# A two-layer graph network: how many of a step's eight tiles of edges the convolutions fetch by matrix products, two in place of three

## The chip, the cores and the metric

The kernel runs on one core of a Trainium2 chip. The core has five engines that run side by side: TensorE (PE, matrix products; the profile shows its weight loads apart, as PEld), VectorE (DVE), ScalarE (ACT), GpSimd (POOL) and SyncE (SP, which here only issues DMAs). They meet through semaphores. The metric is the device time of one execution in microseconds (us), the median of several; less is better.

## The reference, cut to what matters

A graph has 12,500 nodes with 16 features and 412,500 directed edges, sorted by destination. The reference runs a GCN of two convolutions, a residual layer norm, and then a message-passing network of an encoder, two blocks and a decoder, with a second residual layer norm. The part that the change touches is the convolution:

```python
def _gcn_conv(x, row, col, edge_w, W, b, num_nodes):
    ...
    norm = dis[r] * ew * dis[c]
    xw = x @ W.T
    msg = xw[r] * norm[:, None]
    out = jax.ops.segment_sum(msg, c, num_segments=num_nodes)
    return out + b
```

For each edge, the row of its source node is fetched (`xw[r]`), multiplied by the edge's weight, and added up at the edge's destination node. The kernel fetches rows of 16 numbers ahead of the weight matrix, since the matrix can be applied after the sum.

## The kernel before, in words

**Tiles and steps.** The edges are cut into tiles of 128. Eight tiles (`G = 8`) are a step, and 403 steps (`NIST`) go over all edges. `conv_loop` (L728) runs once per convolution, so there are 806 steps of it in an execution; its gathers read `xs_d` in the first convolution and `ys_d` in the second. `block_loop` (L917) then runs 403 steps for each of the two blocks of the message-passing network; it gathers all eight tiles of a step (L997), and it is not touched. Between the loops lie the node phases. Ahead of everything, `tables` and `weights` load and prepare what all stages use.

**Two ways to fetch the rows of a tile.** In the convolutions, the tiles of a step are split by a constant, `XP = 3`:

- `GA = G - XP` tiles, so five, get their rows by indirect DMAs. POOL issues one per tile (L782): it reads 128 indices from `ix` and brings 128 rows of 64 bytes from DRAM into `gt`.
- `XP` tiles, so three, get their rows from a copy of the node table that lies in on-chip memory, as matrix products. The nodes are cut in groups of `GL = 14`; `GN = 7` such groups lie on each partition. DVE compares, for each of the seven groups, the group number of each edge's source with the numbers that a partition holds (L822, seven instructions over `XP*128` columns, output `Oh`). PE multiplies each of these one-hots with the group's rows, held as three bf16 parts whose sum is the fp32 row (L899: `XP` tiles times 7 groups times 3 parts, so 63 products of 128x128 by 128x224 in a step). This leaves 14 rows of 16 numbers for each edge; DVE picks the right one of the 14 with a masked product (L799, one per tile) and a sum (L805).

**The rest of a step.** DVE multiplies all rows by the edge weights (L830, `R`), builds a one-hot of the destinations (L698), and ACT and DVE split the result in three bf16 parts (L859, L835, L873, L815). PE adds up by destination with eight products (L889), ACT copies the sums out (L864) and stores them (L869).

**What orders the work.** Every engine runs its own program over the steps, with stages set off from each other by constant offsets (`L_GA = 3`, `L_PRE = 4`, `L_LN = 5`, `L_SEG = 7`). The buffers set how far they can drift apart: eight `gt` and eight `ix`, so POOL may be up to eight steps ahead of DVE's weighting (waits on `v_ix` and `v_msr` at L778 and L779). At the start of its step DVE waits until the gathers of the item have landed that it will weight at the end of that step (L810). At the end of the loop, POOL issues 24 more gathers for the phase that follows (`gather_lasts`, L724); the next phase begins when every engine has ended the loop.

The lines in which the split stands:

```python
for s in range(GA):                                                   # L781, POOL
    eng.indirect_dma_start(out=gt[k][:, s, :], ...)
for t in range(XP):                                                   # L798, DVE
    last = eng.scalar_tensor_tensor(out=own[:, t, :, :], ...)
for g in range(GN):                                                   # L821, DVE
    last = eng.tensor_scalar(Oh[t % 2][:, g, :], dl[h][:, t % 2 * XP * 128:(t % 2 + 1) * XP * 128], ...)
for t in range(XP):                                                   # L896, PE
    for g in range(GN):
        for n in range(3):
            last = eng.matmul(near_out(k, t), Oh[k][:, g, 128 * t:128 * t + 128], part[n][:, g, :, :], ...)
```

SP brings the group numbers of two steps at a time, spread to all partitions (`dl`, L768); `weights` works them out once, in eight DVE passes over `NIT*XP` columns (L583 to L606).

Of the kernel before, what the change touches and what calls it, by code (L numbers as in the profile page):

```python
# [21 lines left out]
TABW = 258  # L22
EPS = 1e-5
MAGIC = 1597463007.0
XP = 3
GL, GN = 14, 7
ROUND = 12582912.0

# [32 lines left out]
def build(nc, a, out):  # L61
    ctx = ExitStack()
    with ctx:
        def sbuf(c, name, shape, dt=F32):
            return c.enter_context(nc.sbuf_tensor(name, shape, dt))

        def dram(name, shape, dt=F32):
            return nc.dram_tensor(name, shape, dt, kind="Internal").ap()
        def mark(name):
            return Mark(ctx.enter_context(nc.semaphore(name)))  # L70
# [3 lines left out]
        dl_d = dram("dl_d", (NTP * 128,), BF16)  # L74
        hp_d = dram("hp_d", (NIT, XP * 128), F16)
        gi_d = dram("gi_d", (NP,), I32)
# [315 lines left out]
        kept = sbuf(cg, "kept", [128, NTP])  # L392
        colT = kept[:, 0:NIT * XP]
        ys = kept[:, NIT * XP:NIT * XP + C * 16].rearrange("p (c f) -> p c f", f=16)

        def weights():

            with ExitStack() as c:
# [10 lines left out]
                behind = NB * TABW + NB * 64  # L409
                srch, rown = [room[:, behind + n * NIT * XP:behind + (n + 1) * NIT * XP] for n in range(2)]  # L410
                srch = srch.bitcast(I32)
                hpb = room[:, behind + 2 * NIT * XP:behind + 2 * NIT * XP + NIT * XP // 2].bitcast(F16)
                d_sh, v_hp = mark("d_sh"), mark("v_hp")
# [314 lines left out]
        def conv_loop(tag, table, blank=False):  # L728


            FG, FS, GA = 16, 48, G - XP
            L_GA, L_LN, L_MSG, L_SEG, L_ST = 3, 5, 6, 7, 8
# [1123 lines left out]
```

## Time and profile before

| what | us |
|---|---|
| median of 3 runs | 14364.16 |
| lowest and highest | 14356.88, 14367.41 |
| the profiled execution | 14362.16 |
| its span, first to last instruction | 14360.3 |
| busy PE, PEld | 12264.3, 10357.3 |
| busy DVE, ACT, POOL | 9913.0, 3294.3, 10576.7 |

The profiled execution's time and the median differ by 2 us, so shares of the profile can be read as shares of the time. The busy totals are sums over stages that differ: the two convolutions fill the time from about 226 to 5582 us but for the phase between them, the two blocks most of the rest. A stage has to be read by itself, and busy time on PE is that of a pipeline whose ends are modelled. POOL's busy time leaves out the pause between two gathers.

### The profile page before, as it was taken

To read this page: it belongs to the slowest core of one execution; us is meant where nothing else is said; L and a number is where in the kernel's file an instruction comes from. 1 tells how busy PE (TensorE), PEld (TensorE's weight loads), DVE (VectorE), ACT (ScalarE), POOL (GpSimd) and SP (SyncE) were. 2 spreads that over 40 slices of the span, in tenths; PEclk is the share of its full clock that TensorE was granted. 3 is DMA by queue.
4 is the path that set the end of the run, shared out by engine and by line. 5 is a ranking of instruction groups with operands and counts; after the bars stand their busy time and mean duration, and the time that the engine had idled before them with its cause. 6 is when DMAs were issued, how large, how long until landed. Compare 5 with 4: busy or idle time off the path is not lost. (4 is left out here: it accounts for less than half of the span.)

```text
span 14360.3 us, 353598 instructions
## 1 busy us (share of the span) xinstructions
PE 12264.3 (85%) x110861; PEld 10357.3 (72%) x110861; DVE 9913.0 (69%) x27830; ACT 3294.3 (23%) x6407; POOL 10576.7 (74%) x11087
## 2 busy tenths in 40 slices
PE   3999999869999997899999999996776777877776
PEld 3999999769999996666666666664555555655554
DVE  7888888758888887666666666666444444444445
ACT  0111111111111111333333333333111111111112
POOL 5777777677777776677777777776777777777775
PEclk6999999879999997899999999998677777677776
DMA  3222222232222222565566656564555555555552
GB/s 114 53 53 54 53 53 53 51 70 53 53 54 53 53 53 55 145 175 174 174 175 174 175 172 176 173 175 134 138 145 144 145 143 144 145 144 145 143 145 66
DMA packets 1875742, 1650.88 MB, mean 115 GB/s; under 512 B 1263864, under 2 KB 1494108, under 8 KB 1874411
## 3 DMA queue, kind: packets, MB, share of 16 engines
q10 hardware_dynamic: 820104, 850.52, 17.9%
q1 hardware_dynamic: 699372, 520.30, 12.8%
q0 software_dynamic: 355872, 276.24, 11.5%
q14 instruction: 321, 2.63, 0.1%
q8 instruction: 73, 1.20, 0.0%
HBM read 1034.84 MB, written 622.36 MB: 115 GB/s over the span
## 5 line engine op out<-in xcount | busy, mean ns | idle before, releaser
L997 POOL DMA_INDIRECT s_gt<-ta_d,s_ix x6448 | 6101.7, 946 | 2068.2 <-issue 1952.8
L899 PE MATMUL pair<-g_part,g_Oh 128*128 128x224 bf16 x50778 | 5000.1, 259 | 167.3 <-DVE g_Oh L822 167.3
L899 PEld LDWEIGHTS pair<-g_part,g_Oh 128*128 128x128 bf16 x50778 | 4813.4, 98 | 169.6 <-issue 167.6
L782 POOL DMA_INDIRECT g_gt<-ys_d,g_ix x2015 | 1934.6, 960 | 640.4 <-issue 556.5
L782 POOL DMA_INDIRECT g_gt<-xs_d,g_ix x2015 | 1933.4, 960 | 631.5 <-issue 604.3
L698 DVE TENSOR_TENSOR s_P<-psw,dlT 128x1024 f32<-128x1024 f32 x403 | 493.5, 1225 | 1734.0 <-PE psw L1196 1705.9
L1174 PE MATMUL pair<-ident,s_gt 128*128 128x128 f32 x3224 | 623.3, 327 | 1057.8 <-DMA s_gt<-ta_d,s_ix 1057.3
L822 DVE TENSOR_SCALAR g_Oh<-g_dl,iog 128x384 bf16<-128x384 f16 x5642 | 1468.6, 328 | 52.9 <-DMA g_dl<-hp_d 38.5
L1174 PEld LDWEIGHTS pair<-ident,s_gt 128*128 128x128 f32 x3224 | 441.3, 166 | 1184.7 <-issue 710.7
L1196 PEld LDWEIGHTS psw<-s_R,s_P 128*128 128x128 f32 x6448 | 1024.3, 240 | 339.1 <-issue 339.1
L1186 PE MATMUL pair<-s_z,zw 128*128 128x512 f32 x1612 | 1188.1, 827 | 0.0
L859 ACT ACTIVATE g_Rp<-g_R 128x128 bf16<-128x128 f32 x806 | 249.6, 310 | 3845.4 <-DVE g_R L830 3845.4
L1085 ACT ACTIVATE s_hT<-pair 128x512 f32<-128x512 f32 x806 | 481.3, 597 | 2656.0 <-PE pair L1186 1537.1
L1142 PEld LDWEIGHTS pair<-e_w,s_hT 128*128 128x128 f32 x6448 | 856.7, 207 | 311.8 <-issue 297.9
L1142 PE MATMUL pair<-e_w,s_hT 128*128 128x128 f32 x6448 | 993.5, 301 | 4.9 <-DVE NA L1019 2.4
L698 DVE TENSOR_TENSOR g_P<-pair,dlT 128x1024 bf16<-128x1024 f32 x806 | 981.3, 1218 | 0.1
L1196 PE MATMUL psw<-s_R,s_P 128*128 128x64 f32 x6448 | 971.3, 317 | 2.0 <-DVE s_R L1019 1.2
L1196 PEld LDWEIGHTS psw<-NA,s_P 128*128 128x128 f32 x6448 | 795.0, 194 | 209.0 <-issue 206.2
L799 DVE SCALAR_TENSOR_TENSOR g_sel<-iow,kept,pair 128x224 f32<-128x224 f32 x2418 | 929.1, 436 | 1.7 <-PE pair L899 1.7
L1180 PE MATMUL pair<-s_Pt,s_Bw 128*64 128x128 bf16 x19344 | 882.4, 255 | 8.2 <-DVE s_Pt L1028 8.2
L1180 PEld LDWEIGHTS pair<-s_Pt,s_Bw 128*64 128x64 bf16 x19344 | 727.3, 132 | 188.0 <-issue 184.1
L1097 ACT ACTIVATE s_sq<-pair 128x512 f32<-128x512 f32 x806 | 481.6, 597 | 1642.4 <-issue 1375.9
(359 smaller groups left out, 14808.9 us busy)
## 6 DMA issues: line engine op xcount, KB each, us to landing
s_dl<-dl_d SPq DMA_DIRECT2D x404, 512.0 KB
seg_d<-s_sg ACTq DMA_DIRECT2D x403, 512.0 KB
seg_d<-g_sg ACTq DMA_DIRECT2D x806, 192.0 KB
s_Bw<-tb_d ACTq DMA_DIRECT2D x3224, 48.0 KB
s_Bw<-tb_d SPq DMA_DIRECT2D x3224, 48.0 KB
s_gt<-ta_d,s_ix POOLq DMA_INDIRECT x6448
e_d<-s_rT ACTq DMA_DIRECT2D x403, 256.0 KB
s_z<-e_d ACTq DMA_DIRECT2D x403, 256.0 KB
```

The costliest lines, as they stand in the source:

```text
L698: return eng.tensor_tensor(P[:, :, :], bc(columns.rearrange("p (o e) -> p o e", o=1), [128, G, 128]), bc(dlT[:, bass.ds(j * G, G)].rearran ...
L782: eng.indirect_dma_start(out=gt[k][:, s, :], out_offset=None, in_=table[:, :], in_offset=bass.IndirectOffsetOnAxis(ap=ix[k][:, s:s + 1], a ...
L799: last = eng.scalar_tensor_tensor(out=own[:, t, :, :], in0=bc(iow[:, 0:GL].rearrange("p (f l) -> p f l", f=1), [128, FG, GL]), scalar=colT ...
L822: last = eng.tensor_scalar(Oh[t % 2][:, g, :], dl[h][:, t % 2 * XP * 128:(t % 2 + 1) * XP * 128], iog[:, g:g + 1], None, ALU.is_equal)
L899: last = eng.matmul(near_out(k, t), Oh[k][:, g, 128 * t:128 * t + 128], part[n][:, g, :, :].rearrange("p f l -> p (f l)"), start=g == 0 an ...
L997: eng.indirect_dma_start(out=gt[k][:, s, :], out_offset=None, in_=ta_d[:, :], in_offset=bass.IndirectOffsetOnAxis(ap=ix[k][:, s:s + 1], ax ...
L1097: eng.activation(sq[k][:, :, :].rearrange("p s f -> p (s f)"), xs_[k][:, :], ACT.Square).then_inc(a_sq.sem, 1)
L1142: eng.matmul(out[:, 128 * q:128 * q + 128], h[:, 128 * q:128 * q + 128], w[:, :], start=q == 0, stop=False, skip_group_check=True)
L1174: eng.matmul(pre[k][:, 128 * q:128 * q + 128], rows[:, 128 * q:128 * q + 128], ident[:, :], start=q == 0, stop=False, is_transpose=True, s ...
L1180: eng.matmul(pre[k][64 * h:64 * h + 64, 128 * q:128 * q + 128], Bw[(b - L_PRE) % 4][:, t, 64 * n:64 * n + 64], Pt[k][:, 128 * t:128 * t + ...
L1186: eng.matmul(pre[k][:, :], zw[blk][:, :], zt[(b - L_PRE) % DZ][:, :], start=False, stop=True, skip_group_check=True).then_inc(p_pre.sem, 1)
L1196: last = eng.matmul(psw[:, FS * t:FS * t + FS], P[k][:, s, :], RB[:, z8:9 + k:8 + k - z8, s, :] if enc else R[k][:, s, :], start=True, sto ...
```

## The change

One constant. Everything that is built from it follows: six gathers in a step in place of five, 42 products in place of 63, two masked products in place of three, one-hots of 256 columns in place of 384, and smaller tables of the group numbers.

```diff
--- before.py
+++ after.py
@@ -22,7 +22,7 @@
 TABW = 258
 EPS = 1e-5
 MAGIC = 1597463007.0
-XP = 3
+XP = 2
 GL, GN = 14, 7
 ROUND = 12582912.0
```

## Rows read from the trace of the kernel before

**Rows 1.** Busy time in four stretches: engines with (x instructions), TensorE clock, DMA share, GB/s.

```profile
1200.00:2000.00 800.00, 799.74 (x8993) 787.17 (x8991) 718.60 (x2030) 126.03 (x379) 607.11 (x634) 1.00 0.22 53
4400.00:5200.00 800.00, 797.21 (x8985) 786.79 (x8984) 716.32 (x2024) 126.73 (x381) 607.10 (x634) 1.00 0.23 53
8000.00:9600.00 1600.00, 1491.31 (x11857) 1094.12 (x11855) 1085.74 (x2882) 624.60 (x962) 1210.09 (x1280) 0.96 0.60 174
11000.00:11800.00 800.00, 583.48 (x4400) 449.65 (x4399) 388.27 (x1200) 142.59 (x240) 605.20 (x640) 0.77 0.53 144
```

**Rows 2.** Groups by line, 1200 to 2000 us: busy us, mean ns, idle before and releaser.

```profile
L899 PE MATMUL pair<-g_part,g_Oh 128*128 128x224 bf16 x7977 | 785.1, 259 | 0.0
L782 POOL DMA_INDIRECT g_gt<-xs_d,g_ix x634 | 608.1, 959 | 193.2 <-issue 189.5 <-DVE g_R L830 3.7
L822 DVE TENSOR_SCALAR g_Oh<-g_dl,iog 128x384 bf16<-128x384 f16 x889 | 232.7, 330 | 0.0
```

**Rows 3.** Timeline of POOL at both loops' ends: start, length, engine, line, work, idle before.

```profile
2772.72 0.95 POOL L782 DMA_INDIRECT g_gt<-xs_d,g_ix  x1 [0.30 <-issue]
2773.97 0.95 POOL L724 DMA_INDIRECT ahead<-seg_d,lidx  x1 [0.30 <-issue]
...
2802.78 0.94 POOL L724 DMA_INDIRECT ahead<-seg_d,lidx  x1 [0.30 <-issue]
2809.53 2.00 POOL L1283 DMA_INDIRECT ns_late<-seg_d,lidx  x1 [5.80 <-POOLq L37]
...
5581.59 2.00 POOL L1283 DMA_INDIRECT ne_ns_late<-seg_d,lidx  x1 [17.73 <-POOLq L37]
```

**Rows 4.** Groups by line, 11000 to 11800 us (second block).

```profile
L997 POOL DMA_INDIRECT s_gt<-ta_d,s_ix x640 | 606.2, 947 | 195.1 <-issue 192.4 <-DVE s_ix L1039 1.5 <-PE pair L1186 1.2
...
L1174 PE MATMUL pair<-ident,s_gt 128*128 128x128 f32 x320 | 69.7, 357 | 216.5 <-DMA s_gt<-ta_d,s_ix 216.5
```

**Rows 5.** Timeline of PE, one step of the first convolution.

```profile
1510.09 0.36 PE L889 MATMUL psw<-g_Rp,g_P 128*128 128x48 bf16 x8
...
1510.33 6.20 PE L899 MATMUL pair<-g_part,g_Oh 128*128 128x224 bf16 x63
```

**Rows 6.** Groups by line of POOL, the whole execution.

```profile
L997 POOL DMA_INDIRECT s_gt<-ta_d,s_ix x6448 | 6101.7, 946 | 2068.2 <-issue 1952.8 <-DVE s_ix L1039 73.4 <-DVE s_ix L1006 37.5
L782 POOL DMA_INDIRECT g_gt<-ys_d,g_ix x2015 | 1934.6, 960 | 640.4 <-issue 556.5 <-DVE g_R L830 61.9 <-DVE g_ix L791 13.7
L782 POOL DMA_INDIRECT g_gt<-xs_d,g_ix x2015 | 1933.4, 960 | 631.5 <-issue 604.3 <-DVE g_ix L791 17.7 <-DVE g_R L830 9.4
```

**Rows 7.** The gathers of L782: length ns min/median/max, first and last start.

```profile
L782 POOL DMA_INDIRECT g_gt<-xs_d,g_ix x2015: 940/944/1125, 226.5 to 2772.7; - x184
L782 POOL DMA_INDIRECT g_gt<-ys_d,g_ix x2015: 938/944/1624, 2972.1 to 5532.6; - x184
```

**Rows 8.** Timeline of DVE's one-hots and POOL's gathers, second convolution, its start and end.

```profile
3023.26 1.69 DVE L822 TENSOR_SCALAR g_Oh<-g_dl,iog 128x384 bf16<-128x384 f16 x7
...
3024.13 1.62 POOL L782 DMA_INDIRECT g_gt<-ys_d,g_ix  x1 [8.11 <-DVE g_ix L811]
...
5540.67 1.86 DVE L822 TENSOR_SCALAR g_Oh<-g_dl,iog 128x384 bf16<-128x384 f16 x7
5541.39 1.04 POOL L724 DMA_INDIRECT ahead<-seg_d,lidx  x1 [0.30 <-issue]
```

**Rows 9.** Timeline of DVE ahead of the first convolution.

```profile
94.74 0.87 DVE L583 TENSOR_SCALAR NA<-NA 128x1212 f32<-128x1212 int32 x1 [1.82 <-DMA kept<-in_src_c]
...
114.44 1.09 DVE L552 TENSOR_TENSOR hit<-NA,nodei 128x896 f32<-128x896 int32 x1 [2.35 <-DMA NA<-tab_d,tidx]
```

**Rows 10.** DVE's waits, 1200 to 2000 us: us in total, times, longest us.

```profile
DVE g_Rp L815 <- ACT g_Rp L873: 37.3, 127, 0.3
DVE g_R L830 <- issue: 32.6, 126, 0.3
```

**Rows 11.** Busy time of L899 alone, second convolution's start (PE, PEld, clock, DMA, GB/s).

```profile
3023.40:3026.00 2.60, 2.58 (x15) 2.12 (x16) 0.50 0.00 0
```

## What the change will do to the time

> **What bounds the kernel now.** I read the busy time by stretches first, then the groups by line inside a convolution, then POOL's timeline where nothing else holds it.
>
> The stretches show two kinds of stage. In both convolutions PE is busy for 797 to 800 of 800 us at the full granted clock (1.00, the 2.4 GHz level), DVE for 716 to 719, POOL for 607 [rows 1]. So PE looks like the bound and POOL like an engine with a quarter of its time to spare. The second impression is false, and the whole forecast rests on seeing why. Those 607 us are 634 gathers, and between two gathers POOL stands for some 0.30 us that the profile puts down to "issue", that is to nothing it can see: 189.5 of its 193.2 us of idle time [rows 2]. 608 plus 193 us is the whole stretch. What the pause is, the trace does not say, but it shows how constant it is: where POOL issues the 24 gathers behind the loop, with no wait among them, they start 1.25 us apart (2773.97 to 2802.78, 23 intervals), 0.94 for the gather and 0.30 of pause [rows 3].
>
> A stage where POOL alone is the limit confirms that pace. In the second block PE has only 583 of 800 us of work, and its transposes wait 216.5 us for gathered rows to land; POOL's own wait for others is 2.7 us [rows 4]. There, 640 gathers take 800 us: 1.25 us each again.
>
> So a convolution step now has two limits that all but coincide. PE: 63 products in 6.20 us [rows 5], and with the eight sums a step of about 6.31 us (800 us hold 634/5 = 126.8 steps, from rows 2). POOL: 5 x 1.25 = 6.25 us. DVE: 718.6/126.8 = 5.67 us.
>
> **The change, part by part.**
>
> *PE, removed:* 21 of 63 products. 6.20/63 = 0.098 us each, so 2.07 us; PE needs 6.20 x 42/63 + 0.36 = 4.5 us of a step.
>
> *DVE, removed:* a third of the columns of L822, one of three L799, a third of L805. At the least this is nothing, so DVE needs no more than 5.67 us.
>
> *POOL, added:* one gather, 1.25 us. 6 x 1.25 = 7.50 us. That is above every other engine's need, so POOL sets the step, and the rest waits. The saving on PE and DVE is bought at the bound engine's cost and returns nothing: PE will sit idle for 3 us of each step, as it does in the second block.
>
> *What else POOL pays.* In the convolutions a gather lasts 960 ns in the mean against 946 in the blocks [rows 6], though the median is 944 [rows 7]: some are longer. At the end of the second loop one sees which: a gather that starts while L822 is running took 1.04 us [rows 8], against the 0.94 of [rows 3]. The excess of 14 ns x 5 is 0.07 us in a step. After the change L822 is two thirds as wide, and which gather it meets will be set by POOL's own rhythm, as DVE's step starts when a gather lands (L810). Bounds: no gather is hit, 0; one is hit in every step, 0.10 us. I take 0.05, two thirds of today's 0.07, so 7.55 us.
>
> The Trainium skill, "SBUF — State Buffer", section "Who interferes with whom", states that GpSimd and a VectorE instruction in a two-port mode share a port pair as an exclusive lock, and that descriptor generation stops until VectorE ends. That speaks against a change that gives GpSimd more to issue. By it POOL could lose all the time that the seven L822 take in a step, some 1.1 us at two thirds of their width, and the time would be some 1.1 x 806 = 890 us longer than without hits, by estimate; the rows show 0.1 us at a time beside seven L822 that last 1.86 us [rows 8], so the measurement decides.
>
> *A stall that goes:* early in the second loop a gather waits 8.11 us for DVE [rows 8], since POOL has run out of its eight buffers. Eight steps of six gathers last 8 x 7.50 = 60 us instead of 8 x 6.25 = 50, which covers it, and the stall goes; if it stayed, it would cost 8 us. This is in the sum below, as I take the loop from its first gather at full pace.
>
> *The ends of the loops.* In the first, the last gather starts at 2772.72 and the next phase's first at 2809.53, 36.8 us later, of which 30 are the 24 gathers [rows 3]. In the second POOL was up to eight steps ahead, and the phase began later for the others' sake: 5581.59 against a last gather at 5532.6 [rows 3, 7]. After the change the others are at POOL's heels, so 36.8 us hold for both.
>
> *Ahead of the loops:* eight DVE passes of 0.87 us and more [rows 9] get a third shorter. Worth up to 2 us, but DVE waits for POOL's table gathers behind them, 2.35 us at 114.44 [rows 9]; I count nothing. SP's group-number transfers shrink too; in the loop DVE waits for ACT and for "issue" alone [rows 10].
>
> **The sum.** 2418 gathers have 2417 intervals: 2417 x 1.25 = 3021, plus 403 x 0.05 = 20, so 3041 us from first to last start.
> - First convolution: before, 226.5 to 2772.7, 2546 us [rows 7]. Plus 495.
> - Second: before, 2972.1 to 5581.59, 2609.5 us; after, 3041 + 36.8 = 3078. Plus 469.
> - Together plus 964 us. On the profiled execution, 14362.16: 15326. The median of the runs lies 2 us above that execution, so 15328.
>
> With no gather hit it is 40 less, 15288; with one in every step 40 more, 15368. The likeliest case's own range is 15270 to 15390.
>
> **The rivals.**
>
> *POOL is paced by others, not by itself (faster).* If the pause of 0.30 us were slack that a pressed POOL can take back, six gathers would need 6 x 0.944 = 5.66 us, and DVE's 5.67 at most would set the step: 0.64 x 806 = 516 us less, 13848. It decides from a pause below 6.31/6 - 0.944 = 0.11 us. For it: the profile names no cause of the pause, and today the pace fits PE's step. Against it: the 24 gathers behind the loop and the second block, where nobody waits on anybody but POOL, have the same 0.30. Chance 3%; a pause of just about 0.11, with no change, 1%.
>
> *The clock falls and PE binds again (slower still).* With PE busy for 4.5 of 7.5 us, the second block's picture returns: 73% busy, mean clock 0.77 [rows 1]. At the 1.2 GHz level (granted 0.50) 15 products took 2.58 us [rows 11], 0.172 each: 42 of them and eight sums at twice 0.36 take 7.9 us. If PE stayed there, 0.4 x 806 = 300 us come on top: 15650. Against it: that PE would then be busy all the time, and where it is, the clock is 1.00 [rows 1]; and a stretch of low clock that ends is covered by POOL's buffers. Chance 4%.
>
> *One-hots hold a gather up in every step (slower still).* The longest gather, 1.62 us, started while L822 ran [rows 8], 0.68 over the median. One such in each step: 0.68 x 806 = 548 us over the case without hits, 15836. Against it: it is the maximum of 2015 [rows 7]. Chance 4%. The Trainium skill's port rule, as cited above, would give this kind of loss.
>
> That the change does not do what it says is no case: all the loops and tables it names are built from XP.
>
> **How the numbers follow.** The forecast, POOL as the bound at 7.5 to 7.6 us, has 88%, the rivals 4 (of it 1 without change), 4 and 4. Predicted 15328. The range takes in both ends of the hits and some unknown at either side, more above, where two of the rivals lie: 15255 to 15450. About 0.2% (29 us) is what a measurement of this kernel can tell from no change. Faster 0.03, same 0.01, slower 0.96.
>
> **What would show it.** Right: L782 has 4836 gathers, first to last start some 3040 us in each loop; POOL's idle is all "issue"; DVE's first instruction of a step (L811) waits for g_gt to land, a wait that is not among DVE's now [rows 10]; PE is busy near 60%. Hits: a mean gather of 944 ns or up to 960. Wrong: a pause under 0.30 us, or PE busy all through at a clock of 0.50, or a mean gather beyond 1.0 us. The blocks should not move at all.

## The result and the profile after

With two tiles by products and six by gathers, the kernel takes 15347.76 us in the median of eight runs (15343.33 to 15356.69), against 14364.14 us before: a ratio of 1.0686, with a 95% interval of 1.0674 to 1.0697. It is slower by 984 us. The prediction was 15328 in a range of 15255 to 15450.

The busy time of the same kind of stretches, after (columns as in [rows 1]; the third and fourth lines are the first and the second block):

```profile
1200.00:2000.00 800.00, 541.59 (x5290) 488.59 (x5291) 503.18 (x1580) 105.70 (x318) 606.84 (x634) 0.90 0.20 41
4400.00:5200.00 800.00, 539.45 (x5281) 487.20 (x5278) 504.97 (x1589) 105.21 (x317) 606.74 (x635) 0.90 0.20 41
8900.00:10500.00 1600.00, 1484.35 (x11852) 1088.45 (x11850) 1086.11 (x2881) 623.72 (x961) 1209.99 (x1280) 0.97 0.60 174
12000.00:12800.00 800.00, 600.85 (x4400) 463.68 (x4400) 387.13 (x1196) 142.10 (x240) 605.47 (x639) 0.74 0.53 144
```

POOL's column has not moved: 607 us and 634 gathers in 800 us, before and after. It ran at its full pace before and it does now; only that 634 gathers are 127 steps before and 106 after. PE went from 800 us to 541, DVE from 719 to 503: what the change took off them is there, and it is idle time. The blocks are as they were.

The groups by line, 1200 to 2000 us, and the waits of the same stretch (columns as in [rows 2] and [rows 10]):

```profile
L782 POOL DMA_INDIRECT g_gt<-xs_d,g_ix x634 | 607.6, 958 | 193.2 <-issue 193.2
L899 PE MATMUL pair<-g_part,g_Oh 128*128 128x224 bf16 x4442 | 515.3, 283 | 0.0
L822 DVE TENSOR_SCALAR g_Oh<-g_dl,iog 128x256 bf16<-128x256 f16 x735 | 157.5, 305 | 0.0
```

```profile
PE psw L889 <- ACT g_sg L864: 260.4, 106, 3.7
DVE g_ix L811 <- DMA g_gt<-xs_d,g_ix: 260.0, 106, 2.8
...
POOL g_gt L782 <- issue: 193.2, 634, 0.3
```

DVE's first instruction of a step (L811) now waits 260 us for gathered rows to land, once in each of 106 steps. [rows 10] had no such wait. POOL waits for nobody: all of its 193.2 us are the pause.

Where the 984 us lie can be read from POOL's starts: those of L782 (lengths and starts as in [rows 7]), and the first gather of the phase behind each loop.

```profile
L782 POOL DMA_INDIRECT g_gt<-xs_d,g_ix x2418: 940/944/1073, 224.6 to 3276.6; - x186
L782 POOL DMA_INDIRECT g_gt<-ys_d,g_ix x2418: 940/944/1116, 3475.3 to 6527.3; - x186
```

```profile
3313.85 2.00 POOL L1283 DMA_INDIRECT ns_late<-seg_d,lidx  x1 [6.37 <-POOLq L37]
...
6564.57 2.00 POOL L1283 DMA_INDIRECT ne_ns_late<-seg_d,lidx  x1 [6.36 <-POOLq L37]
```

From the first gather of the loop to the first of the next phase: 3089.3 us in each convolution (3313.85 - 224.6, and 6564.57 - 3475.3), against 2583.0 and 2609.5 before [rows 3, 7]. That is 506 and 480 us, 986 in sum; the span grew by 985.8 (15346.1 against 14360.3). All of it stands in the two loops.

### The profile page after: what moved, and what is told of

It is laid out like the page before. It is cut to its first block and busy times, and to the rows that moved or that the text cites. A ratio compares the mean times of both kernels' runs of the same rounds, so it can differ in the third digit from the quotient of the medians.

```text
span 15346.1 us, 318978 instructions
## 1 busy us (share of the span) xinstructions
PE 11256.7 (73%) x93935; PEld 9029.5 (59%) x93935; DVE 9189.2 (60%) x27024; ACT 3290.9 (21%) x6407; POOL 11339.4 (74%) x11893
## 5 line engine op out<-in xcount | busy, mean ns | idle before, releaser
L899 PE MATMUL pair<-g_part,g_Oh 128*128 128x224 bf16 x33852 | 3918.6, 283 | 162.2 <-DVE g_Oh L822 162.2
L899 PEld LDWEIGHTS pair<-g_part,g_Oh 128*128 128x128 bf16 x33852 | 3516.4, 107 | 383.1 <-issue 162.5
L782 POOL DMA_INDIRECT g_gt<-xs_d,g_ix x2418 | 2316.3, 958 | 754.3 <-issue 736.6
L782 POOL DMA_INDIRECT g_gt<-ys_d,g_ix x2418 | 2316.1, 958 | 750.4 <-issue 736.3
L889 PE MATMUL psw<-g_Rp,g_P 128*128 128x48 bf16 x6448 | 311.4, 190 | 1932.6 <-ACT g_sg L864 1932.4
L698 DVE TENSOR_TENSOR s_P<-psw,dlT 128x1024 f32<-128x1024 f32 x403 | 493.3, 1224 | 1737.6 <-PE psw L1196 1724.3
L889 PEld LDWEIGHTS psw<-g_Rp,g_P 128*128 128x128 bf16 x6448 | 240.6, 100 | 2114.3 <-issue 1869.1
L811 DVE COPY g_ix<-srcT 128x8 int32 (+1 forms) x806 | 151.1, 188 | 1882.8 <-DMA g_gt<-xs_d,g_ix 963.7
L822 DVE TENSOR_SCALAR g_Oh<-g_dl,iog 128x256 bf16<-128x256 f16 x5642 | 1209.5, 304 | 48.7 <-DMA g_dl<-hp_d 38.0
L698 DVE TENSOR_TENSOR g_P<-pair,dlT 128x1024 bf16<-128x1024 f32 x806 | 981.6, 1218 | 0.2 <-issue 0.2
```

The costliest lines, as they stand in the source:

```text
L698: return eng.tensor_tensor(P[:, :, :], bc(columns.rearrange("p (o e) -> p o e", o=1), [128, G, 128]), bc(dlT[:, bass.ds(j * G, G)].rearran ...
L782: eng.indirect_dma_start(out=gt[k][:, s, :], out_offset=None, in_=table[:, :], in_offset=bass.IndirectOffsetOnAxis(ap=ix[k][:, s:s + 1], a ...
L889: last = eng.matmul(psw[:, FS * t:FS * t + FS], P[k][:, s, :], Rp[k][:, s, :, :].rearrange("p n f -> p (n f)"), start=True, stop=True)
```

## The experiments

Two theories stood against each other. The first: POOL issues a gather every 1.25 us whatever the others do, was a second bound behind a PE that looks full, and became the only one. The second, in the form of the rivals: the time is PE's, by its clock or by the length of its products, and POOL has time to spare. Beside them a smaller question was open, what lengthens some of the gathers. The chips of the experiments ran the kernel before in 14385 to 14394 us, so their times are compared with that and not with 14364. Where there was one run, no interval can be given.

**One gather less.** The sixth tile of the kernel after the change is not fetched; its rows stay zero.

```diff
-for s in range(GA):
+for s in range(5):
     eng.indirect_dma_start(out=gt[k][:, s, :], ...)
```

> Two tiles by products as after the change, but the sixth tile's gather is left out in both convolutions (its rows stay zero). POOL as the bound: one gather of 1.25 us less in each of 806 steps, 1007 us less than the kernel after the change (15348), so 14340 within 30. If the added time came from PE at a lower clock, or from the longer wait for rows to land, and not from the number of gathers: no change, 15350.

Measured: 14394.67 us, beside 14384.96 of the kernel before. The whole loss goes with one gather, while PE's 42 products stay. It is 55 us above the number expected. By the traces, the two loops took 970 us less than after the change (5208.6 against 6178.5 from the first gather to the next phase) where 1007 were expected, as the mean gather is 968 ns here against 958 (10 ns x 4030 = 40 us); the rest of the kernel, which the edit leaves as it was, took 17 us more in this run:

```profile
L783 POOL DMA_INDIRECT g_gt<-xs_d,g_ix x2015 | 1950.7, 968 | 633.1 <-issue 611.9 <-DVE g_ix L795 19.0 <-DVE g_R L834 1.5
```

**A third of the products, with six gathers and with five.** Only the first of the three bf16 parts of the table is multiplied, once in the kernel after, once in the kernel before.

```diff
-for n in range(3):
+for n in range(1):
     last = eng.matmul(near_out(k, t), Oh[k][:, g, 128 * t:128 * t + 128], part[n][:, g, :, :], ...)
```

> The kernel after the change, with the first of the three parts of the table alone multiplied: 14 products in a step for 42. POOL as the bound: the same time, 15348 within 12, though PE works some 2.8 us less in a step. PE at its lower clock as a part of the bound: below 15250.

> The kernel before, with one of the three parts multiplied: 21 products in a step for 63, five gathers as before. POOL a second bound that was hidden behind PE: 5 x 1.25 us and the lengthened gathers, 6.25 to 6.32 us in a step, so 14300 to 14365. PE the only bound, POOL with a quarter of its time free as its busy share says: DVE's 5.67 us set the step, 13850.

Measured: 15353.67 us with six gathers (after the change: 15347.76, beside 14364.14) and 14354.06 with five (the kernel before beside it: 14384.96). PE's work was cut by two thirds in both, and neither moved by more than 31 us. The stretch from 1200 to 2000 us of the second of them, and its gathers:

```profile
1200.00:2000.00 800.00, 483.10 (x3679) 377.62 (x3680) 718.31 (x2029) 126.63 (x381) 607.08 (x634) 0.69 0.21 53
```

```profile
L782 POOL DMA_INDIRECT g_gt<-xs_d,g_ix x634 | 607.7, 959 | 193.2 <-issue 193.2
```

634 gathers, as in [rows 2]. The kernel before, whose PE is busy for 799.74 of 800 us, already ran at POOL's pace; its PE is 483 us busy here, at a mean clock of 0.69, and no step is shorter: the two loops take 2581.3 and 2601.3 us, beside the 2583.0 and 2609.5 above. A PE that is busy 100% of the time by its row was no proof that PE was the bound.

**The two neighbours of the split.** XP = 1 (seven gathers, 21 products) and XP = 4 (four gathers, 84 products).

```diff
-XP = 3
+XP = 1
```

> XP = 1: seven gathers, 21 products. POOL as the bound: 1.25 us more in each of 806 steps than with two, 15348 + 1007 = 16355 within 30. If transfers or the products' clock were part of the bound, another slope.

> XP = 4: four gathers, 84 products. PE as the bound: 84 x 0.0984 + 0.36 = 8.63 us in a step for 6.31, 14364 + 2.32 x 806 = 16235 within 40, at a granted clock of 1.00. POOL as the only bound: 5.0 us by POOL, DVE's 6.6 us at most set the step, 14600 at most.

Measured: 16332.46 and 15929.79 us, beside 14394.47 of the kernel before. XP = 1 lies on POOL's line, 984 us above the 15348 of XP = 2 and 956 above the 15376.8 that XP = 2 took on this chip (below), where 1007 were expected; by the traces its two loops take 968 us more (7146.5 against 6178.5). Its gathers are shorter, 949 ns in the mean against 958. XP = 4 is PE's side, but 305 us less than expected. Its groups:

```profile
L899 PE MATMUL pair<-g_part,g_Oh 128*128 128x224 bf16 x8147 | 796.4, 259 | 0.0
L782 POOL DMA_INDIRECT g_gt<-xs_d,g_ix x388 | 370.1, 954 | 430.0 <-DVE g_R L830 296.7 <-issue 133.3
```

Here POOL waits 296.7 us for others, and PE, never idle, does 97 steps (388/4) in 800 us: 8.25 us each. The timeline of PE shows why that is less than expected:

```profile
1500.30 8.21 PE L899 MATMUL pair<-g_part,g_Oh 128*128 128x224 bf16 x84
1508.34 0.36 PE L889 MATMUL psw<-g_Rp,g_P 128*128 128x48 bf16 x8
1508.55 8.21 PE L899 MATMUL pair<-g_part,g_Oh 128*128 128x224 bf16 x84
```

The records overlap: the eight sums start before the 84 products have ended, and the next 84 before the sums have. From start to start, in the mean of the 800 us, it is 8.05 us from the products to the sums and 0.20 from the sums to the products, so a product takes 8.05/84 = 0.0958 us and the sums 0.20. The expected step had 0.0984 and 0.36, read from the lengths of such records [rows 5]. In the kernel before, products start 0.0958 us apart too, so PE's own need there was 63 x 0.0958 + 0.20 = 6.24 us, under the 6.32 of a step (five gathers of 959.5 ns and their pauses). The difference lies in short stops around the eight sums, which its busy time does not show.

**What a gather costs.** Each gather of the convolutions fetches 64 rows for 128; the other rows stay zero.

```diff
-eng.indirect_dma_start(out=gt[k][:, s, :], ..., ap=ix[k][:, s:s + 1], ...)
+eng.indirect_dma_start(out=gt[k][0:64, s, :], ..., ap=ix[k][0:64, s:s + 1], ...)
```

> The kernel after the change, each gather of the convolutions for 64 of the 128 rows (the other rows stay zero). What are 1.25 us made of? If the 0.94 us is descriptor work in proportion to rows and the pause of 0.30 us is fixed: 0.77 us a gather, 4.6 us in a step, and DVE or PE near 5 us sets it, 13300. If a gather costs the same whatever its rows: 15348. A part of the 0.94 us fixed: in between, and the mean gather tells how much.

Measured: 15172.18 us. The lengths of its gathers:

```profile
L782 POOL DMA_INDIRECT g_gt<-xs_d,g_ix x2418: 894/903/1087, 225.7 to 3177.6; - x186
```

Half of the rows take 41 ns off a median of 944, and the pause stays 0.30 us. So a gather of 128 rows is nearly all fixed cost on POOL: about 0.86 us, 0.08 for the rows, and the pause, if the two points are joined by a line. One tile more or less is 1.25 us, and making a tile smaller saves next to nothing.

**What lengthens a gather.** After the change a gather takes 958 ns in the mean and 944 in the median. Three forms of L822, the one-hots, were tried in the kernel after the change. First, the tensor-scalar comparison became a tensor-tensor one with both inputs in SBUF:

```diff
-last = eng.tensor_scalar(Oh[t % 2][:, g, :], dl[h][...], iog[:, g:g + 1], None, ALU.is_equal)
+last = eng.tensor_tensor(Oh[t % 2][:, g, :], dl[h][...], bc(iog[:, g:g + 1], [128, XP * 128]), ALU.is_equal)
```

> The kernel after the change, L822 as a tensor-tensor comparison with the group number spread over the columns, in place of the tensor-scalar form; the same result. If the lengthened gathers (958 ns in the mean, 944 in the median) come from a two-port mode of that tensor-scalar form: the mean goes to about 946, 0.08 us less in a step, 15348 - 65 = 15283. If any work of DVE beside a gather lengthens it: no gain, 15348 or more, as L822 takes longer.

Measured: 15436.47 us (15417.69 to 15441.22), 1.0723 of the kernel before (1.0705 to 1.0741): slower than after the change, where it was expected 65 us faster. The mean gather rose to 971 and 973 ns. Then L822 was done for one group of seven, the other one-hots left zero:

```diff
-for g in range(GN):
+for g in range(1):
     last = eng.tensor_scalar(Oh[t % 2][:, g, :], ...)
```

> The kernel after the change, L822 for the first of the seven groups alone (the other one-hots stay zero). If L822 is what lengthens gathers: a mean gather of about 946 ns and 15285 to 15300. If the other instructions of DVE's step do it (L799, L805, L698): 15335 to 15350.

Measured: 15342.28 us (15324.43 to 15344.76), 1.0657 of the kernel before (1.0639 to 1.0675). With the kernel before at the same 14394 us, the kernel after the change took 15376.8 (below), so without six of the seven L822 it is some 35 us less in the medians and 22 in the profiled runs, which is less than expected. The mean gather is 953 ns: L822 is only a part of the cause. The timeline shows what took its place:

```profile
1258.27 0.29 DVE L832 TENSOR_TENSOR g_R<-g_gt,ew 128x128 f32<-128x128 f32 x1 [0.25 <-issue]
1258.37 1.02 POOL L782 DMA_INDIRECT g_gt<-xs_d,g_ix  x1 [0.30 <-issue]
1258.48 1.22 DVE L698 TENSOR_TENSOR g_P<-pair,dlT 128x1024 bf16<-128x1024 f32 x1
...
1259.62 0.28 DVE L837 TENSOR_TENSOR g_rest<-g_R,g_Rp 128x128 f32<-128x128 f32 x1
1259.69 1.03 POOL L782 DMA_INDIRECT g_gt<-xs_d,g_ix  x1 [0.30 <-issue]
...
1261.02 0.95 POOL L782 DMA_INDIRECT g_gt<-xs_d,g_ix  x1 [0.30 <-issue]
```

Both long gathers start while a DVE instruction with two inputs in SBUF runs (the weighting, L830 in the kernel after, and the rest, L835).

The trace of the kernel after the change says the same of all its 4836 gathers, when they are sorted by the DVE instruction that runs at the start of each. Their times above the median add up to 67.2 us: 46.7 of it are in gathers that start while L822 runs, 20.9 in those that start while L830, L835 or L815 runs, which have two inputs in SBUF, and next to nothing in the others. The one-hot of the destinations (L698), longer than any of these but with one input in PSUM, is not such a case: 650 gathers start while it runs, and none is more than 13 ns above the median.

So the last form keeps the tensor-tensor comparison and reads the group numbers from PSUM, and the kernel after the change ran once more beside it:

```diff
+groups = ps[4][:, 128:128 + GN]      # filled once from iog
-last = eng.tensor_scalar(Oh[t % 2][:, g, :], dl[h][...], iog[:, g:g + 1], None, ALU.is_equal)
+last = eng.tensor_tensor(Oh[t % 2][:, g, :], dl[h][...], bc(groups[:, g:g + 1], [128, XP * 128]), ALU.is_equal)
```

> The kernel after the change once more, for a comparison on one chip: 1.0686 of the kernel before, mean gather 958 ns.

> The kernel after the change, L822 as the tensor-tensor comparison again, but with the group numbers read from PSUM, so that it has one input in SBUF and the same length on DVE as with two. If a gather is lengthened where DVE reads two inputs from SBUF (or one in a fast mode) while it starts: the mean gather falls from 958 ns to between 946 and 953, that is 0.03 to 0.07 us in each of 806 steps, 25 to 58 us less than the kernel after the change. If DVE's time in L822 itself lengthens gathers, whatever it reads: the mean stays near the 972 ns of the form with two inputs, some 60 us more than the kernel after the change.

Measured: the kernel after the change 15376.8 us (1.0685, 1.0667 to 1.0702), the form with PSUM 15314.69 (1.0639, 1.0622 to 1.0657). 62 us less in the medians, 31 in the two profiled spans (15344.8 and 15314.0), 47 in the two loops of these profiles (6131.8 against 6179.0). Between the last form and the one with two SBUF inputs, DVE's time for L822 is the same and the gathers are not:

```profile
L822 DVE TENSOR_TENSOR g_Oh<-g_dl,iog 128x256 bf16<-128x256 f16 x735 | 255.3, 416 | 0.0
...
L782 POOL DMA_INDIRECT g_gt<-xs_d,g_ix x2418 | 2346.9, 971 | 754.3 <-issue 736.6 <-DVE g_ix L791 17.7
```

```profile
L824 DVE TENSOR_TENSOR g_Oh<-g_dl,pair 128x256 bf16<-128x256 f16 x748 | 256.7, 415 | 0.0
...
L783 POOL DMA_INDIRECT g_gt<-xs_d,g_ix x2418 | 2290.2, 947 | 755.0 <-issue 736.8 <-DVE g_ix L793 17.9 <-DVE g_R L832 0.3
```

(The first fence is of the form with two SBUF inputs, the second of the form with PSUM; in each, L822's line is of 1200 to 2000 us and the gathers' of the whole loop. Two lines were added, so the numbers shift by one or two.) Same 415 ns a comparison, 971 against 947 ns a gather. What DVE reads decides, not how long it runs: 1599 gathers of the first form start while L822 runs and are 84 ns above the median in the mean; 1605 of the second do, and none is more than 15 ns above it. Where a gather starts decides too. In the kernel after the change, 204 gathers start in the first 150 ns of the rest (L835) and are 68 ns above the median in the mean; the 407 that start later in it are not lengthened. In the last form the weighting and the rest still have two SBUF inputs, but most gathers beside the rest start after its first 150 ns (297 of 411), so the mean of the first loop, 947 ns, is also the median of that run. Why L822 in the tensor-scalar form, with one tensor in SBUF, lengthens gathers as well is not shown by these runs.

The Trainium skill, "SBUF — State Buffer", section "Who interferes with whom", says that a VectorE instruction with two SBUF inputs contends with a GpSimd instruction that reads SBUF, and one with a single SBUF input outside the two-port modes does not. The runs of these two forms agree with it, as a gather does read its list of indices from SBUF. The same section infers that a tensor-tensor instruction leaves descriptor generation alone; for these gathers the measurement differs, 971 ns against 947.

No version here that does the whole work beats the kernel before: every XP tried but 3 loses, and at XP = 3 PE's need (6.24 us) and POOL's (6.25 and the long gathers, 6.32) are 0.08 us apart. The form with a third of the products and five gathers does less work, and was 31 us (0.2%) below the kernel before in one run of each.

## Why the prediction came out as it did, step by step

- **The bound.** Read rightly: POOL paces the loop at 1.25 us a gather, and its idle time is all "issue". The experiments with a third of the products and with one gather less show it; the second-block row ([rows 4]) and the gathers behind the loop ([rows 3]) had said it beforehand.
- **PE as the bound before.** Here the text was too kind to PE. It gave PE's step as 6.31 us and POOL's as 6.25, with PE ahead. The runs put it the other way about: PE needs 6.24, POOL with its long gathers 6.32. The step that failed is PE's price, 0.098 us for a product and 0.36 for the eight sums, read from the records of [rows 5]; where PE never waits, and by the starts, it is 0.0958 and 0.20. That the records overlap could be seen beforehand: 6.20 and 0.36 make 6.56, more than the 6.31 of the step. That error cost nothing in the forecast, as PE does not bind after the change, but it put the expectation for XP = 4 off by 305 us.
- **POOL's sixth gather.** 1.25 us x 806 = 1007 us of the sum; with the gather alone taken away the two loops took 970 us less, and the gathers that were left were 10 ns longer each.
- **The long gathers.** Mis-sized, and this is nearly all of what was missing: 0.05 us a step forecast, (958 - 944) x 6 = 0.08 measured. 0.03 x 806 = 24 us, and the median came out 20 above the prediction. The cause I named, L822, is 46.7/806 = 0.058 us a step of it, close to the term; what the term left out is the gathers that start beside instructions with two inputs in SBUF, 20.9/806 = 0.026. The argument "two thirds of the columns, so two thirds of the loss" had no ground, so that 0.05 lies near L822's share is luck. The rival of a gather held up in every step had its condition met, as 808 gathers start while L822 runs, one for each of the 806 steps in the mean; its price was 0.058 us, not the 0.68 of the longest gather before, nor the 1.1 us of all seven L822.
- **The loops' ends.** 36.8 us foreseen, 37.3 measured in both (3313.85 - 3276.6, 6564.57 - 6527.3).
- **The stall early in the second loop.** Gone as foreseen: no wait of that loop beyond the start lasts longer than the pause, but for one of 0.50 us.
- **The clock.** The granted clock in the loops fell from 1.00 to 0.90, and a step's 42 products took 4.18 us in one and 5.84 in another, in this timeline of PE:

```profile
1504.60 5.84 PE L899 MATMUL pair<-g_part,g_Oh 128*128 128x224 bf16 x42
...
1512.01 4.18 PE L899 MATMUL pair<-g_part,g_Oh 128*128 128x224 bf16 x42
```

Both are below POOL's 7.57 us, so the rival of the clock had its condition half met and its price not paid. The lower clock is also why PE is busy for 68% of the stretch and not for the 60% that was named as a sign. The rivals "faster" fell with the pause: it is 0.30 us in every run, whatever presses on POOL.

## What to carry to other kernels

Add the pauses to an engine's busy time before calling it free: POOL at 76% busy was full, since each gather has a pause behind it that no row of busy time counts. Read the price of a pipelined product from start to start, not from the length of its records, which overlap. An engine that is 100% busy is not thereby the bound; cut its work on the chip, and see whether the time moves. Where work is split between two engines, the split's slope on each side is the price of one unit on that side (here 1.25 us a gather against 21 products of 0.0958 us, 2.01 us), and with both ends met, moving one unit either way costs that price in each step, less only the small distance between the two needs.

## What was not expected of the hardware

- A gather's time hardly depends on its rows: median 944 ns for 128, 903 for 64, and 0.30 us of pause behind either.
- A DVE comparison of 415 ns lengthened POOL's gathers or not by where its second operand lay: mean 971 and 973 ns in the two loops with it in SBUF (the longest 2.1 and 2.4 us), 947 and 949 with it in PSUM.
- PE's busy row read 799.74 of 800 us in a loop that another engine paced.
